# The last group's logits by seven half-size products a strip, with strip sums on GpSimd

**Trace summary.** How to read it: one execution, slowest core, us unless ns; L and a number is a source line. 1 busy time by engine, 2 the same in 40 slices (tenths; PEclk the granted TensorE clock), 3 DMA queues, 4 the chain that set the end, 5 groups by cost and what they waited for, 6 DMA issues and landing times.

```text
span 2141.5 us, 32011 instructions
## 1 busy us (share of the span) xinstructions
PE 2063.5 (96%) x12722; PEld 1060.0 (49%) x12722; DVE 1561.3 (73%) x1673; ACT 816.1 (38%) x1009; POOL 1136.2 (53%) x830
## 2 busy tenths in 40 slices
PE   5669999999999999999999999999999999999999
PEld 4545555555555555444444444444444444444444
DVE  8999998888878877454577777787877855644544
ACT  6866676444544545435211212232212122221121
POOL 6675562888688855657366767666776500000000
PEclk9779999999999999999999999999999999999999
DMA  9999997999899988879589999887989975567665
GB/s 317 334 239 294 285 333 247 307 253 256 240 275 239 248 297 280 310 240 340 171 292 329 319 310 313 293 280 257 334 306 349 371 245 167 194 235 235 219 226 182
DMA packets 222050, 586.82 MB, mean 274 GB/s; under 512 B 21840, under 2 KB 121040, under 8 KB 218576
## 3 DMA queue, kind: packets, MB, share of 16 engines
q1 hardware_dynamic: 91424, 264.21, 36.3%
q0 software_dynamic: 77632, 218.16, 35.8%
q10 hardware_dynamic: 52848, 102.41, 12.6%
HBM read 448.21 MB, written 136.48 MB: 273 GB/s over the span
## 4 chain that ended last, share of the span: by engine, by line
PE 81%; DVE 7%; POOL 6%; ACT 3%; issue 2%; DMA 1%; DVEq 1%; SPq 0%
PE banks_ps L1347 46%; PE banks_ps L1240 23%; PE banks_ps L1252 6%; PE banks_ps L1222 6%; POOL gathered L589 4%; DVE row_hots L687 2%; POOL gathered L567 2%; ACT counts L1005 2%; DVE keys L689 2%; ACT counts L999 1%; DMA mid<-emb 1%; DVE ring L694 1%; DMA gathered<-emb,ret_rows 0%; DVE recip L704 0%; PE banks_ps L1270 0%
## 5 line engine op out<-in xcount | busy, mean ns | idle before, releaser
L1240 PE MATMUL banks_ps<-mid,ring 128*128 128x512 f16 x3136 | 724.9, 379 | 1.7 <-ACT mid L1023 1.7
L567 POOL DMA_INDIRECT gathered<-emb,ret_rows x460 | 570.1, 1239 | 285.7 <-DVE gathered L732 127.3
L1347 PE MATMUL banks_ps<-counts,keys 128*128 128x500 f16 x2400 | 510.5, 374 | 0.0
L1347 PE MATMUL banks_ps<-counts,mid 128*128 128x500 f16 x2400 | 508.2, 374 | 0.0
L1240 PEld LDWEIGHTS banks_ps<-mid,ring 128*128 128x128 f16 x3136 | 292.3, 98 | 307.2 <-issue 3.8
L589 POOL DMA_INDIRECT gathered<-emb,ret_rows x184 | 352.1, 1913 | 123.3 <-ACT ring L1013 51.3
L965 DVE SCALAR_TENSOR_TENSOR ring<-banks_ps,out_scale,counts 128x1000 f32<-128x1000 f32 x160 | 201.2, 1257 | 259.7 <-PE banks_ps L1347 258.7
L1347 PEld LDWEIGHTS banks_ps<-counts,mid 128*128 128x128 f16 x2400 | 233.1, 97 | 272.3
L687 DVE TENSOR_TENSOR row_hots<-pair_columns,keys 128x2048 f16<-128x2048 f16 x256 | 313.0, 1223 | 71.8 <-PE banks_ps L1222 70.7
L1347 PEld LDWEIGHTS banks_ps<-counts,keys 128*128 128x128 f16 x2400 | 231.6, 97 | 269.6 <-DVE counts L778 0.2
L1222 PE MATMUL banks_ps<-keys,row_hots 128*128 128x98 f16 x4096 | 279.6, 224 | 62.0 <-DVE keys L689 47.2
(11 more groups left out here) (129 smaller groups left out, 874.5 us busy)
## 6 DMA issues: line engine op xcount, KB each, us to landing
logits<-ring ACTq DMA_DIRECT2D x99, 1000.0 KB, 6.5
ring<-emb_parts SPq DMA_DIRECT2D x147, 512.0 KB, 6.0
counts<-proj_t SPq DMA_DIRECT2D x75, 1000.0 KB, 5.5
counts<-emb SPq DMA_DIRECT2D x14, 1792.0 KB, 10.4
emb_parts<-ring SPq DMA_DIRECT2D x49, 512.0 KB, 6.6
mid<-emb SPq DMA_DIRECT2D x46, 512.0 KB, 8.7
counts<-proj_b SPq DMA_DIRECT2D x75, 250.0 KB, 4.5
gathered<-emb,ret_rows POOLq DMA_INDIRECT x660, 6.3
```

Of the source, the lines that this page charges most:

```text
L567: pool.indirect_dma_start(slots[group][:, a], None, source, column(block, r * SLOT + a))\
L1240: last = pe.matmul(pooled_ps[:, m], ring_v[:, p % RING, c, part, m * P:(m + 1) * P], cvt[:, p % CVT, c], start=(i == 0 and c == 0 and part ...
L1347: last = pe.matmul(banks_ps[:, logit_bank(n), 0:W], fused[g // 2][:, f, k, at_user:at_user + P], strip_parts[:, t % 2, w, k, :], start=(k ...
```

**Timings so far.**

| | before |
|---|---|
| median of 3 runs | 2142.83 us (2142.32 to 2144.07) |
| span of the profiled execution | 2141.5 us |
| TensorE busy | 2063.5 us, 96% |
| VectorE busy | 1561.3 us, 73% |
| ScalarE busy | 816.1 us, 38% |
| GpSimd busy | 1136.2 us, 53%, none in the last quarter |

**Reference program.**

```python
fused = gate * user + (1 - gate) * retrieved      # 2048 x 512, f32
logits = fused @ W_proj.T + b_proj                # 2048 x 12500, f32
```

**Change tried.** For the last group only, the 512 users by 500 items by 512 contraction of a strip is cut into halves in all three dimensions. Seven products of 256 x 250 x 256 (Strassen's method in Winograd's form) take the place of eight; each is 12 matmuls of 250 columns (two blocks of users, two contraction chunks, three f16 parts), 84 a strip in place of 48 of 500 columns. Sums of the users' quarters are made once on VectorE; four differences of strip quarters and one of bias halves are made for every strip on GpSimd. ScalarE writes the bias, divided by the output's scale, into two banks ahead of their first product (1, and 5); products 1, 6, 7 and 4 of a strip then go on adding into one bank, 5 and 3 into another, and ScalarE copies the bank out between them. Three corners of the output are a bank plus a copy (VectorE), the fourth a bank alone (ScalarE). The scales' f16 headroom grows by one bit. In the core of the diff the engine of each part is, in order: GpSimd's `sum_items`, the loops of VectorE and ScalarE over strips, TensorE's `make_product`.

```diff
+    for k in range(NS + 2):
+        PRODUCTS += [(p, k - late) for p, late in ((1, 0), (4, 2), (2, 1), (7, 1), (3, 1), (6, 0), (5, 0))
+                     if 0 <= k - late < NS]
...
+            def sum_items(k):
+                t, sums = PLAIN + k, item_sums[:, k % 2]
+                pool.wait_ge(strip_in[t % 2], 16 * (t // 2 + 1))
+                if k >= 2:
+                    pool.wait_ge(piece_low[1], k - 1)
+                    pool.wait_ge(piece_low[3], k - 1)
+                pool.tensor_tensor(sums[:, 1], strip_half(k, 0, 1), strip_half(k, 0, 0), ALU.subtract)
+                pool.drain()
+                pool.tensor_tensor(sums[:, 0], strip_half(k, 1, 1), sums[:, 1], ALU.subtract).then_inc(items_summed, 1)
+                pool.tensor_tensor(sums[:, 2], strip_half(k, 1, 1), strip_half(k, 0, 1), ALU.subtract)
+                pool.drain()
+                pool.tensor_tensor(sums[:, 3], strip_half(k, 1, 0), sums[:, 0], ALU.subtract).then_inc(items_summed, 1)
+            for k in range(NS):
+                step_bias(k)
+                sum_items(k)
...
+            for k in range(NS + 1):
+                if k < NS:
+                    low_piece(k, 2)
+                if k + 1 < NS:
+                    high_first(k + 1)
+                if k > 0:
+                    move_upper_left(k - 1)
+                    move_lower_right(k - 1)
+                if k + 1 < NS:
+                    low_piece(k + 1, 0)
+                if k > 0:
+                    move_upper_right(k - 1)
+                if k < NS:
+                    low_piece(k, 3)
+                if k + 1 < NS:
+                    low_piece(k + 1, 1)
...
+            for k in range(NS + 2):
+                if 0 < k <= NS:
+                    copy_fifth(k - 1)
+                if k < NS:
+                    copy_first(k)
...
+                if k >= 2:
+                    move_lower_left(k - 2)
+                if k < NS:
+                    seed_fifth(k)
+                if k + 1 < NS:
+                    seed_first(k + 1)
+                if k < NS:
...
+                    high_piece(k, 3)
+                if k + 1 < NS:
+                    high_piece(k + 1, 1)
+                if 2 <= k < NS + 1:
+                    store_unit(k - 2)
+                if k + 1 < NS:
+                    high_piece(k + 1, 2)
+                if 0 < k < NS:
+                    copy_sixth(k)
...
+            def make_product(p, k):
+                q = PIECE_OF[p][0]
+                if p == 1:
+                    pe.wait_ge(first_seeded, k + 1)
...
+                elif p == 6:
+                    pe.wait_ge(first_copied, k + 1)
+                elif p == 7:
+                    pe.wait_ge(sixth_copied, k + 1)
+                elif p == 4:
+                    pe.wait_ge(lower_right, k + 1)
+                elif p == 5:
+                    pe.wait_ge(fifth_seeded, k + 1)
+                elif p == 3:
+                    pe.wait_ge(fifth_copied, k + 1)
...
+                pe.wait_ge(piece_low[q], k + 1)
+                for u in range(2):
+                    to = banks_ps[:, last_bank(p, k), u * HW:(u + 1) * HW]
+                    for m in range(2):
+                        for at, (f, w) in enumerate(((0, 0), (0, 1), (1, 0))):
+                            last = pe.matmul(to, users7[:, f, USERS_OF[p], m, u * P:(u + 1) * P], items_of(k, w, p, m),
+                                             start=(p == 2 and m == 0 and at == 0), stop=(m == 1 and at == 2),
+                                             skip_group_check=(p != 2))
+                last.then_inc(product_made, 1)
```

More of the change, by code:

```diff
@@ L152, in pooling_program @@
     TURNS = 3 * NS
+    PLAIN = 2 * NS
     STEPS = [(t, half * GROUP_BLOCKS + j) for half in range(2) for t in range(2) for j in range(GROUP_BLOCKS)]
-    STEPS += [(t, j) for t in range(2, TURNS) for j in range(2 * GROUP_BLOCKS if t < NS else GROUP_BLOCKS)]
+    STEPS += [(t, j) for t in range(2, PLAIN) for j in range(2 * GROUP_BLOCKS if t < NS else GROUP_BLOCKS)]
     LAST = len(STEPS)
+    HW = W // 2
+    PRODUCTS = []
+    for k in range(NS + 2):
+        PRODUCTS += [(p, k - late) for p, late in ((1, 0), (4, 2), (2, 1), (7, 1), (3, 1), (6, 0), (5, 0))
+                     if 0 <= k - late < NS]
+    made_by = {product: n + 1 for n, product in enumerate(PRODUCTS)}
+    USERS_OF = {1: 0, 2: 1, 3: 6, 4: 2, 5: 3, 6: 4, 7: 5}
+    PIECE_OF = {1: (0, 0), 6: (1, 0), 5: (1, 1), 2: (2, 0), 3: (2, 1), 7: (3, 0), 4: (3, 1)}
     def ended(t):
@@ L163, in pooling_program @@
     strip_steps = {"square": {9: 2}, "sum": {10: 2}, "high": {12: 2}, "low": {12: 2}}
-    for t in range(3, TURNS):
+    for t in range(3, PLAIN):
         begun = STEPS.index((t - 1, 0))
@@ L295, in pooling_program, with piece, strip_half, piece_source @@
         dense_ps = [count_ps[:, 1], count_ps[:, 2]]
+        def piece(s, part, q):
+            at = (0, 1, 3, 5)[q] * W
+            return pieces[:, s % 2, part, at:at + (W if q == 0 else 2 * W)]
+        def strip_half(s, rows, half):
+            return strip[:, (PLAIN + s) % 2, 2 * rows:2 * rows + 2, half * HW:(half + 1) * HW]
+        def piece_source(s, q):
+            if q == 0:
+                return strip_half(s, 0, 0)
+            if q == 2:
+                return strip[:, (PLAIN + s) % 2, 2:4].rearrange("p k w -> p (k w)")
+            at = 0 if q == 1 else 2
+            return item_sums[:, s % 2, at:at + 2].rearrange("p q k w -> p (q k w)")
+        def shaped_piece(s, part, q):
+            there = piece(s, part, q)
+            return there.rearrange("p (k w) -> p k w", k=2) if q == 0 else there
+        def items_of(s, part, p, k):
+            q, place = PIECE_OF[p]
+            there = piece(s, part, q)
+            at = k * W + place * HW if q == 2 else (2 * place + k) * HW
+            return there[:, at:at + HW]
+        def last_bank(p, k):
+            if p in (1, 6, 7, 4):
+                return (KH + 1, KH + 2, 0)[k % 3]
+            return 1 + k % 2 if p in (5, 3) else KH - k % 2
+        last_scale = recip[:, 0:2 * NS].rearrange("p (a n) -> p a n", a=2)
+        def shaped(copy):
+            return copy.rearrange("p (u w) -> p u w", u=2)
+        def users_of_part(t, part):
+            if part == 0:
+                return users7[:, t, 0:2].rearrange("p q k u -> p (q k) u")
+            return users7[:, t, 2] if part == 1 else users7[:, t, 3:7].rearrange("p q k u -> p (q k u)")
+        def user_source(part):
+            if part == 0:
+                return user_t[:, :, 0:256]
+            return user_t[:, 2:4, 256:512] if part == 1 else user_sums.rearrange("p q k u -> p (q k u)")
+        def halves(bank):
+            return banks_ps[:, bank, 0:W].rearrange("p (u w) -> p u w", u=2)
+        def corner(k, lower, right):
+            return rows[:, (LAST // ROWS + k) % ROW_SLOTS, 2 * lower:2 * lower + 2, right * HW:(right + 1) * HW]
         def logit_bank(n):
@@ L371, in pooling_program @@
         last_stored = sem("last_stored")
+        users_summed = sem("users_summed")
+        last_scaled = sem("last_scaled")
+        users_high = sem("users_high")
+        users_low = sem("users_low")
+        last_bias_in = [sem(f"last_bias_in{s}") for s in range(2)]
+        steps_made = sem("steps_made")
+        items_summed = sem("items_summed")
+        piece_high = [sem(f"piece_high{q}") for q in range(4)]
+        piece_low = [sem(f"piece_low{q}") for q in range(4)]
+        product_made = sem("product_made")
+        first_seeded = sem("first_seeded")
+        fifth_seeded = sem("fifth_seeded")
+        first_copied = sem("first_copied")
+        sixth_copied = sem("sixth_copied")
+        fifth_copied = sem("fifth_copied")
+        upper_left = sem("upper_left")
+        upper_right = sem("upper_right")
+        lower_left = sem("lower_left")
+        lower_right = sem("lower_right")
         def wait_pair(eng, p):
@@ L830, in low_both, with sum_users @@
                                                  ALU.mult, ALU.subtract).then_inc(both_low, 1)
+            def sum_users(part):
+                quarter = [[user_t[:, 2 * k:2 * k + 2, half * 256:(half + 1) * 256] for half in range(2)] for k in range(2)]
+                dve.drain()
+                if part == 0:
+                    dve.tensor_tensor(user_sums[:, 0], quarter[0][1], quarter[1][1], ALU.add)
+                    dve.tensor_tensor(user_sums[:, 2], quarter[0][0], quarter[0][1], ALU.subtract)
+                else:
+                    dve.tensor_tensor(user_sums[:, 1], user_sums[:, 0], quarter[0][0], ALU.subtract)
+                    dve.drain()
+                    dve.tensor_tensor(user_sums[:, 3], quarter[1][0], user_sums[:, 1], ALU.subtract)\
+                        .then_inc(users_summed, 1)
@@ new lines, in low_users, with scale_last @@
+            def low_users(part):
+                dve.wait_ge(users_high, part + 1)
```

(146 more changed lines are left out.)

73 lines of the change are left out of this document (69 added, 4 removed).

**Outcome.** The kernel now needs 0.88% less time.

| | before | after |
|---|---|---|
| median | 2142.80 us (2142.32 to 2144.07) | 2123.86 us (2123.53 to 2127.39) |
| ratio | | 0.9912, 95% interval 0.9900 to 0.9924 |
| span of the profiled execution | 2141.5 us | 2125.1 us |
| TensorE busy | 2063.5 us | 2041.3 us |
| VectorE busy | 1561.3 us | 1662.5 us |

The kernel is 18.9 us faster. The profiled execution of after is the slowest of the four (2127.39 us), so it shows some 3.5 us more lost than the median has.

A forecast was written before the change was run, and what follows sets the result against it. TensorE, without idle time in the last group, was taken to set the pace: 28.8 us saved over 25 strips, less 4 us at the first, gave 2118 us; possible VectorE-GpSimd exclusion raised the forecast to 2124 us, range 2113 to 2150.

The forecast's parts named there:

- the 10 us that it took back: Last group: 4 us for the first strip, the rest for VectorE and GpSimd excluding each other, 2124 against 2118.
- 84 matmuls of 250 columns at 106.9 ns, 8.98 us a strip: TensorE, last group: each strip's matmuls, timed by the same count as the old 500-column ones, take 8.98 us.
- the 91 ns of the matmuls of 98 columns: TensorE: profiled matmuls with own weight loads follow within 91 ns, so loads stay hidden under 250 columns' 104 ns.
- 28.8 us saved, 4 taken back at the first strip: TensorE: twenty-five strips save 28.8 us; 4 us lost at the first, whose products follow each other without distance.
- VectorE 7.2 us and ScalarE 6.7 us a strip, both fit alone: Last group, each strip: VectorE's and ScalarE's own work, 7.2 and 6.7 us, each keeps within TensorE's 8.98 us.
- the two rows that the forecast named: Profile times for 2,000 elements: 2,293 ns for VectorE's low parts, 1,962 ns for ScalarE's passes, used to size their strip work.
- GpSimd must not hold VectorE up by over 1.8 us a strip, with an even chance that it costs something: Main rival, last group: VectorE's 4.9 us of two-SBUF-input work and GpSimd's exclude each other and add up; even chance of costing.
- the pure sum: Whole kernel at 2118 us, without any cost for VectorE and GpSimd excluding each other.
- A strip of 10.5 us if the two exclude each other fully: Strongest slower case, last group: full VectorE-GpSimd exclusion, GpSimd over 5.5 us, strip 10.5 us, kernel 2156 us; slower 0.18.

**Why the prediction was right in sum, and where its steps missed.**

The prediction was 2124 us, range 2113 to 2150, and the measured time is 2123.86. That it came so near is luck. Of the 10 us that it took back, 4 were for the start, which cost 5.2 in the profiled execution, and 6 for VectorE and GpSimd holding each other up, which cost 2 to 4; some 2.3 went where it had no term. The main cause is the one it named: seven half-size products a strip in place of eight on TensorE, which had no idle time. With one product made twice, so that the columns are as many as before, the kernel took 2153.36 us, 9.7 more than the kernel before took beside it (2143.64).

- *84 matmuls of 250 columns at 106.9 ns, 8.98 us a strip.* Measured 107.2 ns and 9.00 us, from 2,076 matmuls in 222.51 us without a stop when GpSimd's four differences were cut to one column of each 250. Weight loads stayed hidden, as forecast from the 91 ns of the matmuls of 98 columns.
- *28.8 us saved, 4 taken back at the first strip.* In the profiled execution the start cost more. From product 1 of the first strip (1883.42 us) to the second strip (1894.99) 11.57 us went by, in which 36 half-size matmuls and the 12 of the last old step had 6.4 us of work: 5.2 lost. Of these, 3.2 are waits (2.36, 0.27 and 0.59) and some 1.5 are products 6 and 5, which took 1.81 and 2.56 us in place of 1.45 as the granted clock fell. Behind most of it is a stall of 7.1 us on GpSimd between its first two differences, which the prediction did not have. With a small pair of differences made early, the stall moved out of the way, the same stretch took 7.87 us (1882.55 to 1890.42, product 5's start at 1889.14 and its 12 matmuls), 1.5 lost, at a clock of 1.00, and the kernel took 2121.64 us.
- *VectorE 7.2 us and ScalarE 6.7 us a strip, both fit alone.* VectorE's own durations without GpSimd's reads come to 3 x 1.25 + 0.74 + 0.48 + 3 x 0.73 = 7.2 us, as forecast (0.48 is the first high part, ahead of GpSimd's first difference). ScalarE's come to 3 x 1.12 + 6 x 0.67 = 7.4; the term was set 0.7 too low and cost nothing. By proportion the two rows that the forecast named give only 4.0 us for the low parts, in place of its 4.5, and 5.9 for ScalarE, in place of its 6.7; what it put on top for shorter instructions had no row.
- *GpSimd must not hold VectorE up by over 1.8 us a strip, with an even chance that it costs something.* It held it up by about that: VectorE is busy for 98 of 100 us, and for 79 to 81 with GpSimd's four differences cut to one column. So cut, the kernel took 2119.43 us, 4.4 less, but a part of that is the first strip, whose start was shortened too. Against the kernel with the early pair, whose start was as short, it is 2.2 us, so the holding up itself cost 2 to 4 us, less than the 6 by which the forecast lay above the pure sum. The Trainium skill (SBUF — State Buffer, "Who interferes with whom") says that a VectorE instruction with two SBUF inputs contends with a GpSimd one that reads SBUF, that one in a two-port mode contends with GpSimd too, and that one with at most one SBUF input outside those modes does not. The trace agrees: a low part of 500 elements took 1,359 ns against 740 with the sums cut, and a move out of a bank 727 with them against 738, so it isn't held. The one-input high part was held too, 1,115 against 538; by that rule it would be in a two-port mode, which no row here names.
- *A strip of 10.5 us if the two exclude each other fully.* This step was too high. Alone, GpSimd's five differences take 1.06 + 1.16 + 1.25 + 1.16 + 0.63 = 5.3 us and VectorE's excluded work 5.0, together 10.2; yet the pace of the pair, with TensorE's load cut by a third, was 9.12. A held instruction needs less than its whole time after the other's end: a low part of 500 ended 0.53 us after GpSimd's end where it takes 0.74 alone, and a difference 0.93 after VectorE's where it takes 1.06. At several changes of turn in a strip that is of the size of the missing 1.1 us; this last sum is argued, not measured apart.
- *What the prediction did not see* is how near the second limit lies. It took TensorE to set the pace with the others below it. With a third of the matmuls left out the kernel still took 2123.32 us, with GpSimd's four differences cut to one column 2119.43, and with both 2076.47. So the change has moved the stage from one limit to two that are equal within 0.12 us a strip, 9.00 us on TensorE and 9.12 on VectorE with GpSimd. Over the last twelve strips the pair needed 9.04 in that run, and in the whole change TensorE made 1,008 matmuls, from 1987.71 us on, without a stop.

The account of the two profiled executions, before and after: of 28.8 us, 0.6 went with the 0.3 ns a matmul, 5.2 at the start, 4.4 from the second strip on (2,064 matmuls of 107.2 ns are 221.3 us, and they took from 1894.99 to about 2120.7), and 1.7 on two late low strips ahead of the stage (waits of 0.50 us at 1854.2 and 1.17 at 1865.7), beside VectorE's and ScalarE's work on the users; the kernel before runs through there without a stop, and the prediction had no term for them. That leaves 16.9; the spans differ by 16.4, and about 0.5 us stays unaccounted for. The profiled execution of after is 3.5 us slower than the median, so in the median some of these losses are smaller; which ones no profile shows.

**What to carry to other kernels.**

When one engine is full, sparing its work pays at once, but the work that is moved must be priced on the pair of engines that hold each other up, not on each alone: VectorE and GpSimd fitted a strip of 9 us one by one, with 7.2 and 5.3 us, and together needed 9.0 to 9.1. After such a change, take a part of the load from each suspected limit alone and from both: if single cuts give little and the double cut gives much, the limits are tied, and the next step has to lower both. Such a cut can also change when the work starts, so read its gain against a run with the same start. The first-time cost of an engine's new work belongs early, where nobody waits for it.

**What the runs showed of the hardware.**

GpSimd stood for 7.11 us after its first difference and the drain behind it, just as long with differences of 2 elements a partition as with 500, and for 9.74 us when a first pair was put early; no later pair had it in any run. The Trainium skill (GPSIMD Engine Reference, "Instruction dispatch") says that the first call to freshly loaded code on these cores pays for loading it, about 6 us, without an instruction in the profile; the length is of that kind, but two differences had already been made ahead of the stall, and no run here shows what was loaded.

TensorE's granted clock fell to 0.5 (1.2 GHz) between 1891 and 1893 us, behind a wait of 2.36 us and 12 matmuls; with the stall on GpSimd out of the way, that wait did not occur and the clock stayed at 1.00 from 1877 to 2100 us.
